# One fused pass for the residual, the output projection, the statistics and the second layer's query, key and value products

**Trace summary.** One profiled execution on the slowest core, in us unless ns is written; L12 is line 12 of the kernel. 1 busy time (PEld: TensorE's weight loads), 2 busy tenths in 40 slices (PEclk: granted clock), 3 DMA queues, 4 the chain that ended last, 5 costly groups with the idle time before them and its releaser, 6 DMA issues. The chain is left out here.

```text
span 2453.7 us, 70415 instructions
## 1 busy us (share of the span) xinstructions
PE 2231.2 (91%) x30569; PEld 1304.4 (53%) x30569; DVE 1669.6 (68%) x2554; ACT 1183.9 (48%) x2106; POOL 1029.7 (42%) x624
## 2 busy tenths in 40 slices
PE   3998988999999985998997999999985899999999
PEld 2555654555555564554753555555564455555554
DVE  4766777998799444766677998799636655555554
ACT  1010125777777831110124777777842555555554
POOL 1856003777577862657002777577863000000000
PEclk9999998999999996999998999999996899999999
DMA  5001244110100054001234210110045413223130
GB/s 134 1 1 53 68 158 125 38 27 22 32 22 14 9 169 121 1 1 54 68 119 133 65 30 22 26 25 17 8 139 182 110 64 106 74 85 106 54 98 16
DMA packets 157960, 159.39 MB, mean 65 GB/s; under 512 B 46590, under 2 KB 153862, under 8 KB 156134
## 3 DMA queue, kind: packets, MB, share of 16 engines
q1 hardware_dynamic: 145984, 145.07, 20.2%
q10 hardware_dynamic: 11658, 9.74, 1.4%
HBM read 108.91 MB, written 45.65 MB: 63 GB/s over the span
## 5 line engine op out<-in xcount | busy, mean ns | idle before, releaser
L1227 ACT ACTIVATE probs<-banks 128x512 f32<-128x512 f32 (+1 forms) x1300 | 707.3, 580 | 183.5 <-PE banks L1317 117.9
L1181 POOL TENSOR_TENSOR pairs<-probs 128x1024 f32<-128x1024 f32 (+1 forms) x288 | 654.6, 2281 | 256.5 <-ACT probs L1227 206.2
L1239 DVE TENSOR_REDUCE top<-banks 128x3 f32<-128x1536 f32 (+5 forms) x364 | 576.4, 1583 | 132.3 <-PE banks L1286 64.5
L1317 PE MATMUL banks<-q_terms,k_terms 97*32 97x256 f16 (+1 forms) x10384 | 471.9, 268 | 13.1 <-issue 5.7
L1336 PE MATMUL banks<-probs,values 128*32 128x256 f32 (+2 forms) x5792 | 399.7, 352 | 4.2 <-ACT sums L1212 2.6
L1317 PEld LDWEIGHTS banks<-q_terms,k_terms 97*32 97x32 f16 x10384 | 233.8, 95 | 221.2 <-ACT probs L1227 108.6
L418 POOL TENSOR_TENSOR scores<-biased,nmask 112x1008 f32<-112x1008 f32 x112 | 234.2, 2105 | 167.9 <-DVE biased L514 112.3
L1842 PE MATMUL banks<-xs,w_sb 128*128 128x448 f16 x1344 | 274.7, 355 | 7.2 <-DVE xs L1770 5.3
L1864 PE MATMUL banks<-hid,w_sb 128*128 128x448 f16 x1344 | 272.4, 353 | 0.0
L1240 DVE TENSOR_REDUCE top<-banks 128x1 f32<-128x512 f32 (+5 forms) x364 | 226.4, 622 | 0.0
L1782 DVE SCALAR_TENSOR_TENSOR weighed<-gel,up_h,comb_b 128x896 f32<-128x896 f32 x112 | 129.0, 1152 | 142.9 <-ACT gel L1677 142.5
(11 more groups left out here) (182 smaller groups left out, 2518.5 us busy)
## 6 DMA issues: line engine op xcount, KB each, us to landing
comb_b<-comb_rows SPq DMA_DIRECT2D x14, 1792.0 KB
base<-in_x SPq DMA_DIRECT2D x6, 1568.0 KB, 14.4
q_terms<-parts SPq DMA_DIRECT2D x144, 64.0 KB
keys<-in_x SPq DMA_DIRECT2D x4, 1568.0 KB, 8.7
stream_rows<-tiles SPq DMA_DIRECT2D x2, 3136.0 KB, 14.9
parts<-split SPq DMA_DIRECT2D x56, 112.0 KB, 2.9
v_rows<-v_tile SPq DMA_DIRECT2D x56, 112.0 KB, 2.8
tiles_again<-stream_rows SPq DMA_DIRECT2D x14, 448.0 KB, 9.1
```

Of the source, the lines that this page charges most:

```text
L1181: pool.tensor_tensor(pairs[:, n % PAIRS, :, 0:w], probs[:, step % STEPS, :, 0:w], probs[:, (step + 1) % STEPS, :, 0:w], ALU.add).then_inc( ...
L1227: act.activation(probs[0:keys, step % STEPS, h:h + heads, at:w], scores_at(ps[ST[slot[u] % len(ST)]], s, j, heads), ACT.Exp, scale=rate).t ...
L1239: dve.tensor_reduce(top[0:rows, r % 2, 0:HC - 1, kb], banks[0:rows, TRIO:TRIO + HC - 1, 0:w], AX.X, ALU.max).then_inc(max_done, 1)
L1317: mm = pe.matmul(bank[lane:lane + span, col + at:col + w], k_terms[c][:, h + k, 128 * tile + lane:128 * tile + lane + span], q_terms[:, b, ...
```

**Timings so far.**

| what | value |
| --- | --- |
| median of 3 runs | 2454.22 us (2453.38 to 2457.1) |
| profiled execution, its own time | 2455.51 us |
| span of its profile | 2453.7 us |
| TensorE matmul busy | 2231.2 us, 91% |
| VectorE busy | 1669.6 us, 68% |
| ScalarE busy | 1183.9 us, 48% |
| GpSimd busy | 1029.7 us, 42% |
| mean granted clock of TensorE | 0.957 of full speed |

**Task.**

```python
x = x + _L0_conv_ref(_gn(x), L0_conv_qkv_w, L0_conv_qkv_b, L0_conv_proj_w, L0_conv_proj_b, L0_conv_relative_bias)
t = _to_tokens(x)
t = t + _L1_attn_ref(_ln_t(t), L1_attn_w_qkv, L1_attn_b_qkv, L1_attn_w_proj, L1_attn_b_proj)
...
# in _L0_conv_ref, at its end
out = jnp.einsum('oc,bchw->bohw', proj_w, out) + proj_b[None, :, None, None]
# in _L1_attn_ref, at its start
qkv = x @ w_qkv + b_qkv
q, k, v = jnp.split(qkv, 3, axis=-1)
```

**Patch.** The output projection moves into the second block. There a tile's bank is first written by two transposes of x, and the projection accumulates on top. Projection, statistics, normalisation and turning run in groups of four tiles, several groups in flight. The scale of queries and keys no longer comes from their largest value: it comes from a bound, made of the largest norm of a weight column and the largest bias, and is multiplied into the weights before the products. ScalarE and VectorE then write both halves straight from the bank. The values stay in SBUF, in tiles of 128 tokens, and x is loaded a second time into a buffer of its own, without the wait for the last scores. In the first block a ring of six value tiles has five, and small buffers share memory with a larger one. The diff, cut to its core:

```diff
+        rows = loop.enter_context(nc.sbuf_tensor("rows", [128, KT, CH], F32))
+        x_again = rows[:].rearrange("p k c -> p (k c)")[:, 0:CC * TOK].rearrange("p (c t) -> p c t", c=CC)
...
+                pb_row = both.enter_context(nc.sbuf_tensor("pb_row", [128, CH], F32))
+                proj_in, xres_in = sem("proj_in"), sem("xres_in")
...
         o_grid = wide[:].rearrange("p c (a b) -> p c a b", b=SIDE)
-        x_again = keys
-
         w_in, tab_in, vb_in, border_in = sem("w_in"), sem("tab_in"), sem("vb_in"), sem("border_in")
...
                 src = bass.AP(corner_rows.tensor, k * CORNER * HEADS, [[NC * CORNER * HEADS, K2], [1, CORNER * HEADS]])
                 sp.dma_start(corner_bias[lane:lane + K2, k].rearrange("p x h -> p (x h)"), src).then_inc(border_in, 16)

-            sp.wait_ge(s_ready, ITEMS)
             for c in range(CC):
                 sp.dma_start(x_again[:, c, :], x[bass.ds(image * CH + c * 128, 128), :]).then_inc(xres_in, 16)
...
-            pe.wait_ge(const_in, 32)
-            for i in range(NT):
-                if i >= 4:
-                    pe.wait_ge(p_done, i - 3)
-                bank = ps[i % 4]
-                pe.matmul(bank[0:PT, 0:CH], wide[:, 0, i * PT:(i + 1) * PT], wproj[:, 0, :], start=True, stop=False)
-
-                for c in range(CC):
-                    pe.matmul(bank[0:PT, c * 128:(c + 1) * 128], x_again[:, c, i * PT:(i + 1) * PT], ident[:],
-                              start=False, stop=False, skip_group_check=True)
-                mm = pe.matmul(bank[0:PT, 0:CH], wide[:, 1, i * PT:(i + 1) * PT], wproj[:, 1, :], start=False, stop=True)
-                mm.then_inc(p_ready, 1)
...
+        t_raw = sb("t_raw", [128, NT, 6])
+        xhat = sb("xhat", [128, 2 * GT, CH])
+        lo = sb("lo_halves", [128, 2, CC, TOK], F16)
+        b_row = sb("b1_row", [128, 2 * CH])
+        squares = sb("squares", [128, CC, 2 * CH])
...
-            sp.dma_start(vb_row[0:PT, :], b_qkv[2 * CH:3 * CH].rearrange("(a c) -> a c", a=1).broadcast_to([PT, CH])).then_inc(w_in, 16)
-            sp.dma_start(stream_rows.rearrange("(i t) c -> t i c", t=PT), tiles[0:PT]).then_inc(stream_out, 16)
+            sp.dma_start(b_row[:], b_qkv[0:2 * CH].rearrange("(a c) -> a c", a=1).broadcast_to([128, 2 * CH])).then_inc(w_in, 16)
+            sp.dma_start(vb_row[:], b_qkv[2 * CH:3 * CH].rearrange("(a c) -> a c", a=1).broadcast_to([128, CH])).then_inc(w_in, 16)
+            for g in range(NS):
+                sp.wait_ge(p_done, GT * (g + 1))
+                sp.dma_start(stream_rows[g * SUP:(g + 1) * SUP, :].rearrange("(i t) c -> t i c", t=PT),
+                             tiles[0:PT, g * GT:(g + 1) * GT, :]).then_inc(stream_out, 16)
+            for m in range(UNITS):
+                kind, c, _ = unit(m)
+                j = m % NS
+                if j in ENDS:
+                    begin = ENDS[ENDS.index(j) - 1] + 1 if j != ENDS[0] else 0
+                    span = slice(begin * SUP, (j + 1) * SUP)
+                    sp.wait_ge(hi_done, m + 1)
+                    sp.dma_start(parts[kind, c, 0, :, span], hi[kind][:, c, span]).then_inc(halves_out, 16)
+                    sp.wait_ge(lo_done, m + 1)
+                    sp.dma_start(parts[kind, c, 1, :, span], lo[:, kind, c, span]).then_inc(halves_out, 16)
+            sp.wait_ge(stream_out, 16 * NS)
+            sp.wait_ge(halves_out, 16 * 2 * 2 * CC * len(ENDS))
...
+        def _(pool):
+            pool.memset(ones[:], 1.0).then_inc(ones_set, 1)
+            pool.wait_ge(w_in, 64)
+            pool.tensor_tensor(squares[:], w[:, :, 0:2 * CH], w[:, :, 0:2 * CH], ALU.mult).then_inc(squares_done, 1)
...
+        def _(act):
+            for g in range(NS + 1):
+                if g < NS:
+                    cols = slice(g * GT, (g + 1) * GT)
+                    act.wait_ge(agg_done, GT * (g + 1))
+                    act.activation(std[0:PT, cols], stats[0:PT, cols, 1], ACT.Sqrt, bias=eps[0:PT, 0:1]).then_inc(std_done, 1)
+                if g:
+                    for i in range(GT * (g - 1), GT * g):
+                        act.wait_ge(turned, i + 1)
+                        act.activation(wide[:, :, i * PT:(i + 1) * PT], ps[4 + i % 4][:, 0:2 * PT].rearrange("p (c t) -> p c t", c=CC),
+                                       ACT.Copy).then_inc(turned_evac, 1)
+                if g == 1:
+                    act.wait_ge(longest_done, 1)
+                    act.activation(norm[:], longest[:], ACT.Sqrt, scale=float(CH)).then_inc(norm_done, 1)
+                if g == NS - 1:
+                    for kind in range(2):
+                        act.wait_ge(chain, 4)
+                        each = w[:, :, kind * CH:(kind + 1) * CH]
+                        act.activation(each, each, ACT.Copy, scale=factors[:, kind:kind + 1]).then_inc(w_up, 1)
...
+                act.wait_ge(qk_ready, m + 1)
+                act.activation(hi[kind][:, c, cols], ps[m % 4][:, 0:SUP], ACT.Identity,
+                               bias=qkb_up[:, kind * CC + c:kind * CC + c + 1], scale=1.0).then_inc(hi_done, 1)
...
+            dve.wait_ge(proj_in, 32)
+            for g in range(NS + 1):
+                if g == 2:
+                    dve.wait_ge(w_in, 64)
+                    dve.tensor_reduce(most_bias[:], b_row[:].rearrange("p (k c) -> p k c", k=2), AX.X, ALU.max, apply_absolute_value=True)
+                    dve.wait_ge(norms_ready, 1)
+                    dve.tensor_reduce(longest[:], ps[7][:, 0:2 * CH].rearrange("p (k c) -> p k c", k=2), AX.X, ALU.max).then_inc(longest_done, 1)
+                if g == 3:
+                    dve.wait_ge(norm_done, 1)
+                    link(dve.tensor_tensor(bound[:], norm[:], most_bias[:], ALU.add))
+                    link(dve.tensor_scalar(bound[:], bound[:], 1e-6, None, ALU.max))
+                    link(dve.reciprocal(inverse[:], bound[:]))
+                    link(dve.tensor_scalar(factors[:], inverse[:], SPLIT_MAX, None, ALU.mult))
+                    link(dve.tensor_tensor(bounds[:], bound[:, 0:1], bound[:, 1:2], ALU.mult))
+                    dve.tensor_scalar(exp_scale[:], bounds[:], SCALE / (SPLIT_MAX * SPLIT_MAX), None, ALU.mult)
+                    for kind in range(2):
+                        cols = slice(kind * CC, (kind + 1) * CC)
+                        dve.tensor_scalar(qkb_up[:, cols], qkb[:, cols], factors[:, kind:kind + 1], None, ALU.mult).then_inc(b_up, 1)
+                if g < NS:
+                    for k in range(GT + 1):
+                        i = GT * g + k
...
+                            dve.wait_ge(p_ready, i + 1)
...
+                        if k:
+                            dve.wait_ge(p_done, i)
+                            dve.bn_stats(t_raw[0:PT, i - 1, :], tiles[0:PT, i - 1, :]).then_inc(ts_done, 1)
...
+                        dve.wait_ge(ts_done, i + 1)
+                        dve.bn_aggr(stats[0:PT, i, :], t_raw[0:PT, i, :]).then_inc(agg_done, 1)
+                if g:
+                    cols = slice((g - 1) * GT, g * GT)
+                    dve.wait_ge(std_done, g)
+                    dve.reciprocal(rstd[0:PT, cols], std[0:PT, cols]).then_inc(rstd_done, 1)
+                    dve.wait_ge(rstd_done, g)
+                    for i in range(GT * (g - 1), GT * g):
+                        if i >= 2 * GT:
+                            dve.wait_ge(turned, i - 2 * GT + 1)
+                        dve.tensor_scalar(xhat[0:PT, i % (2 * GT), :], tiles[0:PT, i, :], stats[0:PT, i, 0:1], rstd[0:PT, i:i + 1],
+                                          ALU.subtract, ALU.mult).then_inc(xhat_done, 1)
...
-                                         in1=hi[kind][:, c, cols], op0=ALU.mult, op1=ALU.subtract).then_inc(lo_done, 1)
+                dve.scalar_tensor_tensor(out=lo[:, kind, c, cols], in0=ps[m % 4][:, 0:SUP], scalar=qkb_up[:, kind * CC + c:kind * CC + c + 1],
+                                         in1=hi[kind][:, c, cols], op0=ALU.add, op1=ALU.subtract).then_inc(lo_done, 1)
...
                 dve.wait_ge(v_ready, m + 1)
...
+                dve.tensor_tensor(values[0:n, m, :], ps[4 + m % 4][0:n, 0:CH], vb_row[0:n, :], ALU.add).then_inc(v_evac, 1)
...
+            def project(g):
+                for i in range(GT * g, GT * (g + 1)):
+                    if i >= 4:
+                        pe.wait_ge(p_done, i - 3)
+                    bank = ps[i % 4]
+                    for c in range(CC):
+                        pe.matmul(bank[0:PT, c * 128:(c + 1) * 128], x_again[:, c, i * PT:(i + 1) * PT], ident[:], start=(c == 0),
+                                  stop=False, is_transpose=True, skip_group_check=True)
+                    for c in range(CC):
+                        mm = pe.matmul(bank[0:PT, 0:CH], wide[:, c, i * PT:(i + 1) * PT], wproj[:, c, :], start=False, stop=(c == CC - 1),
+                                       skip_group_check=True)
+                    mm.then_inc(p_ready, 1)
...
+            def turn(g):
```

(158 more changed lines are left out.)

63 lines of the change are left out of this document (26 added, 37 removed).

**Forecast.** TensorE was taken to bound the projection and the query and key products. Terms of 1.5, 39, 3.5, 42, 22 and 4 us make 112 instead of 141, saving 29 an image, 58 in all: 2396 us, range 2382 to 2414.

**After the run.** Run time went down by 2.7%.

The changed kernel took 2388.88 us (median of 4 runs), beside 2455.35 us before, with a fourth run added to the three of the table above: a ratio of 0.9726, with a 95% interval of 0.9707 to 0.9746, or 66.5 us less. 2396 us were forecast. The spans of the two profiles differ by 2453.7 - 2386.2 = 67.5 us. By their timelines the stage that the change rebuilds gives 53.9 us over the two images, and 14.0 us come from the attention behind it, whose products are the same.

What follows compares the result with a forecast made beforehand.

Steps and rivals of the forecast that it cites:

- The start of the projection: Block change before the projection: 1.5 us from its last input, where TensorE had waited from 229.0 to 233.1 us.
- A transpose halves the residual's third of the projection: Projection, 28 tiles: one instruction instead of two halves the residual's third of streamed columns, 38 us to 32.
- Turning and norms fit in between, so the 16 us between projection and products go: Fused projection: turning, about 5 us of TensorE, and norms, 2 us, fit in, removing 16 us before the products.
- 42 us of query and key products: Query and key products, bounded by TensorE: they stay at 42.4 us for 28 units, 1.51 us each.
- 25 value tiles in 22 us, and no wait for the largest value: Value tiles after the products: 25 at 0.86 us each need 22 us, and the wait for the largest value goes.
- 4 us to the attention's first maximum: From the block's end to the attention's first maximum: 4 us, without the values' way through DRAM.
- The forecast let the attention be as long as before: Attention behind the changed stage: no saving counted there; all 29 us an image come from the stage ahead of it.
- The strongest way to slower: Bank read by ScalarE then VectorE, unpipelined: 2.9 us a unit, 39 us more per image, about 2474 us; slower chance 0.03.

**Why the number held, and which of its reasons did not.**

In this section a sum is the time from the projection's input to the first sum of the attention's output stage, added over both images. It fell by 67.9 us, from 1307.0 to 1239.1, and the kernel from 2455.35 to 2388.88 us. The main cause is two detours that are gone: the second pass, which the scale of queries and keys needed behind the last product, and the values' way through DRAM. In a kernel that projects, normalises and turns one phase after the other, putting back first the one and then the other cost 20.6 and 16.8 us, together 37.4 of the 67.9.

The cause is not the overlap of projection, normalising and turning. Without it the kernel took 2381.76 us, and the sum was 4.3 us shorter. But the overlap and the scale known ahead depend on each other: with the overlap left in, putting back the largest value alone cost only 5.6 us, and with the largest value back, the overlap was worth 10.7 us. Only their 16.3 us together is independent of the order. With the values alone put through DRAM, the sum grew by 20.0 us. The residual by transposes gave 13.0 us when it alone was put back, and the earlier load of x 6.8 us by the traces. About 15 of the 67.9 us remain that no kernel singled out. Differences of under about 5 us say little here: among the kernels that keep the values in SBUF, the attention alone took from 503.6 to 507.9 us an image.

- The start of the projection: the forecast had 1.5 us from the last input to the first product of the projection, where it had been 4.1 us, held by the second load of x. It measured 0.45 us: right in its reason, and 1 us too long.
- A transpose halves the residual's third of the projection: right. A tile went from 1.30 to 1.08 us, and with ordinary products for the residual put back the kernel took 2398.58 us, against 2388.88.
- Turning and norms fit in between, so the 16 us between projection and products go: the start of the first query product was forecast 44 us after the input (1.5 + 39 + 3.5), and came after 42.7. The 5 us in it for turning, where the row before showed 9.6 us busy, were right too: seven groups of four tiles took 0.77 us each. The size was right, but beside the scale known ahead it bought nothing. With all three phases one after the other the first product came 4.4 us later, and the kernel took 2381.76 us. In the fused form the turning ends in two short waits of TensorE, which is busy for 1.64 of 4.5 us there, and in the first image the granted clock over the first 9.1 us of products was 0.66. Without the overlap it was 1.00.
- 42 us of query and key products: this is the step that failed in the stage. They took 50.0 us in the first image and 47.0 in the second. In the first, 4.9 us of this are the lower clock, 0.8 us the last turning between them and 1.9 us a wait for VectorE's halves; in the second the clock took 2.0 us. The forecast took the old pace as given, though it had put other work in front of the products.
- 25 value tiles in 22 us, and no wait for the largest value: right, 22.2 us from the last product to the last value, where it had been 36.0. With the largest value put back and the phases apart it was 30.1.
- 4 us to the attention's first maximum, its first work on VectorE, without the values' way through DRAM: mis-sized, it was 0.9, since no transfer was left to wait for. With that way put back it was 3.4.
- The forecast let the attention be as long as before. This is the other step that failed. It shortened from 511.4 to 504.6 us, and from 512.3 to 505.1 in the second image. With the values alone put through DRAM it was 511.0 us again, and the kernel took 2406.04 us. There the attention's first products came 10.2 us after the first maximum instead of 6.8, and about 3 us more were lost in the next 40 us. TensorE's granted clock in the first 22 us was 0.58 instead of 0.84, but a kernel that had 0.68 there, with the largest value put back, needed no longer for the attention (504.8 us). What the other 3 us are is open.

The changed stage saved 25.4 and 28.5 us in the two images, where 29 were forecast, and the attention gave 6.8 and 7.2 us more. That the sum, 58 us forecast and 66.5 measured, came out so near is in part luck: the products' miss, 7.6 and 4.6 us, and the attention's, 14.0 us, have opposite signs. By the stage alone the time would be an estimated 2455.35 - 53.9 = 2401 us, still in the range of 2382 to 2414; with the attention's gain and the products at the forecast 42 us it would be about 2377 us, below it. The strongest way to slower, a chain from TensorE over ScalarE to VectorE that does not pipeline and takes 2.9 us for a unit of 448 columns of queries or keys, did not come about: with TensorE at its full clock a unit took 1.50 us, as before.

**What to carry to other kernels.**

Where a bound for a scale can be had from the inputs, take it ahead of the products: the pass that waits for the last product cost 20.6 us over two images where nothing else hid it. Look at what a block's transfers hold up in the next one, since that can cost more than the wait at its end: here 6.5 us an image against 2.4. Undo the parts of a change together as well as alone, since two of them can hide each other's worth. Before engines are interlaced to fill TensorE, see whether the new order leaves it with short waits right in front of its densest work; running one phase after the other may be as fast, as it was here.

**What the runs showed of the hardware.**

A float32 copy by TensorE cost half when it was a transpose. The pair for a tile, two outputs of 112 x 128, took one instruction each and 0.22 us to the start of the next product (239.51 to 239.73); as ordinary products it took two instructions each and 0.43 us (237.92 to 238.35).

The granted clock fell behind short stretches of little work: to 0.66 behind 4.5 us in which TensorE was busy for 1.64, and to 0.70 over 22 us behind 6.0 us with 0.84 busy. The price of it on dense work is in the query and key products, 47.3 us busy instead of 42.4. The same waits did not always cost the same: in the second image the products behind them took 47.0 us instead of 50.0. The clock rose on transposes alone. In the kernel with its phases apart, TensorE did nothing but 56 transposes from 267.25 us on, and the windows of that stretch are:

```profile
271.00:274.30 3.30, 3.18 (x21) 2.48 (x20) 3.19 (x12) 3.16 (x10) 0.00 (x0) 0.76 0.00 0
274.30:277.80 3.50, 3.11 (x19) 1.75 (x18) 2.85 (x9) 3.32 (x10) 0.00 (x0) 1.00 0.00 0
```

The Trainium skill, page "TensorE: Matmul & The Clock Gate", section "Part 4: PE-mode transpose", says that the full clock does not engage for transposes. This trace, with float32 transposes, does not agree: the clock went from a mean of 0.76 to 1.00 while only transposes ran.
